# Four residual layers on one core: residual held centered, normalizations moved between engines, a new hand order

### What is the reference?

```python
x = x + _layernorm(L0_attn(_layernorm(x), ...))   # 4 blocks: linear attention, gelu MLP 128-512-128
x = x + _layernorm(L0_ffn(_layernorm(x), ...))    # dequantized 128-512-128 MLP with silu
x = x + _layernorm(L1_attn(_layernorm(x), ...))   # two gates, exponential decay, scan over the tokens
x = x + _layernorm(L1_ffn(_layernorm(x), ...))    # fp4-quantized gate, up (352 wide) and down products

def _layernorm(x, axis=-1, eps=1e-05):
    m = jnp.mean(x, axis=axis, keepdims=True)
    v = jnp.var(x, axis=axis, keepdims=True)
    return (x - m) / jnp.sqrt(v + eps)
```

### What was edited?

The residual is centered once on GpSimd (`center_res`, after the first normalization of the input), so that squares take no bias and affines no offset, and the mean is added back before the end (`restore_res`). The offset products are gone. GpSimd takes 15 of the 24 affines as one operation each (`center_h` for 5 sequences, `center_e` for 4, `center_x` for 6); VectorE keeps 2 of 14, ScalarE 7 of 10. Five more `lift_h` go from GpSimd to VectorE. VectorE's second list also loses 5 statistics and gains 2; 3 of the `copy_h` and 2 of the `magic_h` go to ScalarE. ScalarE's second list switches 14, 9 and 9 times to the exponential, gelu and silu tables, where it had 16, 11 and 11. The first steps are written out by hand too, the weight loads start two sequences later, and the split of the first weight stands further down on GpSimd. Banks and the orders of all lists are new; `keep_busy` has 13 products where it had 15.

```diff
-B_A = (4, 6, 4, 6, 4, 6, 4, 6)
+B_A = (4, 6, 4, 5, 6, 1, 0, 2)
...
                 if b == 1:
                     sp.dma_start(was[0], wa[0]).then_inc(wa_in[0], 16)
+                if b == 3:
                     sp.dma_start(w1s, w1[0]).then_inc(s["w1_in"], 16)
...
-                if n == 3:
+                if n == 4:
                     split_w1(0)
+                if n == 7:
                     constants()
...
-                step(rsqrt(ve_2[:, n, :], rs_2[:, n, :], *mean_sq(n, acc2, mv_2, summed), EPS))
-                pool.tensor_tensor(off2[:, n, :], nmu0[:, n, :], rs_2[:, n, :], ALU.mult).then_inc(s["off2_done"], 1)
+                rsqrt(ve_2[:, n, :], rs_2[:, n, :], *mean_sq(n, acc2, mv_2, summed), EPS).then_inc(s["gain2_done"], 1)
...
+            def over(ap):
+
+                return ap.unsqueeze(2).broadcast_to([P, C, P])
+
+            def center_res(n):
+
+                pool.wait_ge(s["norm_done"], n + 1)
+                pool.wait_ge(s["mu0_done"], n + 1)
+                pool.tensor_tensor(tok(row(res, n)), tok(row(res, n)), over(nmu0[:, n, :]), ALU.add)\
+                    .then_inc(s["res_centered"], 1)
+
+            def restore_res(n):
+
+                pool.wait_ge(s["x_normed"], n + 1)
+                pool.tensor_tensor(tok(row(res, n)), tok(row(res, n)), over(nmu0[:, n, :]), ALU.subtract)\
+                    .then_inc(s["res_whole"], 1)
+
+            def affine(n, dst, gain, done):
+
+                pool.tensor_tensor(tok(dst), tok(row(res, n)), over(gain[:, n, :]), ALU.mult).then_inc(s[done], 1)
...
-                    last = act.activation(row(xT, n)[:, o], src[:, o], ACT.Square, bias=bias, accum_out=acc[:, n, c:c + 1])
+                    last = act.activation(row(xT, n)[:, o], src[:, o], ACT.Square, accum_out=acc[:, n, c:c + 1])
...
-                    last = act.activation(dst[:, o], row(res, n)[:, o], ACT.Identity, bias=off[:, n, c:c + 1],
-                                          scale=gain[:, n, c:c + 1])
+                    last = act.activation(dst[:, o], row(res, n)[:, o], ACT.Identity, scale=gain[:, n, c:c + 1])
...
-                    last = dve.tensor_scalar(dst[:, o], row(res, n)[:, o], gain[:, n, c:c + 1], off[:, n, c:c + 1],
-                                             ALU.mult, ALU.add)
+                    last = dve.tensor_scalar(dst[:, o], row(res, n)[:, o], gain[:, n, c:c + 1], None, ALU.mult)
...
-            def add_o(n):
+            def add_o(n, **by):
                 dve.wait_ge(s["rso_ready"], n + 1)
+                after(dve, by)
                 scaled_sum(n, row(res, n), bank[B_O[n]], rso, row(res, n), "o_added")
```

More of the change, by code:

```diff
@@ L39 @@
 LAST = STEPS - NB
-B_A = (4, 6, 4, 6, 4, 6, 4, 6)
[L41 to L55, removed]
+B_A = (4, 6, 4, 5, 6, 1, 0, 2)
+B_H = (4, 0, 4, 6, 2, 6, 4, 0)
+B_F = ((4, 0, 4, 5), (0, 6, 2, 4), (2, 6, 4, 6), (4, 6, 0, 6), (1, 2, 0, 0), (4, 6, 4, 6), (4, 2, 5, 4), (6, 2, 1, 1))
+B_Z = (6, 4, 1, 0, 0, 6, 4, 1)
+B_Y = (4, 2, 1, 0, 0, 6, 4, 1)
+B_E = (3, 6, 2, 2, 2, 4, 6, 5)
+B_R = (3, 4, 2, 2, 6, 4, 3, 5)
+B_I = (0, 6, 1, 3, 2, 6, 2, 5)
+B_S = (1, 1, 3, 0, 3, 0, 2, 1)
+B_Q = (0, 3, 4, 1, 3, 0, 4, 0)
+B_G = ((0, 6, 0, 1), (0, 2, 1, 5), (5, 3, 1, 3), (2, 6, 1, 5), (3, 4, 3, 2), (0, 2, 0, 5), (4, 2, 1, 4), (0, 2, 2, 0))
+B_U = ((1, 3, 6, 2), (2, 0, 6, 2), (2, 5, 4, 0), (4, 3, 2, 4), (6, 5, 0, 3), (5, 6, 2, 1), (5, 0, 3, 2), (4, 3, 4, 1))
+B_T = ((1, 4, 6), (2, 5, 0), (1, 0, 1), (0, 0, 1), (1, 1, 4), (0, 1, 0), (1, 4, 1), (4, 6, 4))
+B_O = (1, 4, 3, 6, 5, 3, 1, 4)
+B_W = (6, 6, 6)
+B_V = 6
 def sandwich(nc, x, wa, wo, w1, w2, vb, wri, vecs, q1, q2, s1, s2, wgu, wd, out):
@@ L113, in sandwich @@
         acca, accd, accs, acco, acc1, acc2, acc3 = (sb(f"acc{k}", [P, NB, C]) for k in "adso123")
-        off1, off2, off3 = (sb(f"off{k}", [P, NB, C]) for k in range(3))
         stw, mvw = sb("stw", [P, 3, 6]), sb("mvw", [P, 3, 2])
@@ L381, in slot @@
                 at(sum1, 2 * t - 12)
-            for t in range(-4, 16):
+            inv_in(0); inv_in(1); inv_in(2); inv_in(3); inv_in(4); inv_in(5); sum1(0); sum1(1); inv1(0); inv1(1)
+            inv_in(6); round1(0); inv_in(7); round1(1); sum1(2); sum1(3); inv1(2); inv1(3); sum2(0); round1(2)
+            round1(3); inv2(0); sum1(4); sum2(1); sum1(5); inv1(4); inv1(5); inv2(1); round1(4); sum2(2); inv2(2)
+            round1(5); sum1(6)
+            for t in range(10, 17):
                 slot(t)
@@ L433, in inv_o, with center_h, center_e, center_x @@
                 rsqrt(veo[:, n, :], rso[:, n, :], *mean_sq(n, acco, mvo, summed), EPS).then_inc(s["rso_ready"], 1)
+            def over(ap):
[11 more added lines that the diff above has]
+                pool.tensor_tensor(tok(dst), tok(row(res, n)), over(gain[:, n, :]), ALU.mult).then_inc(s[done], 1)
+            def center_h(n, **by):
+                pool.wait_ge(s["nn_done"], n + 1)
+                after(pool, by)
+                affine(n, row(xT, n), rsg, "hp_done")
+            def center_e(n, **by):
+                pool.wait_ge(s["gain2_done"], n + 1)
+                need(pool, "e_turned", n - 1)
+                after(pool, by)
+                affine(n, xe[n % 2], rs_2, "e_normed")
+            def center_x(n, **by):
+                pool.wait_ge(s["gain3_done"], n + 1)
+                need(pool, "qx_done", n - 1)
+                if n < 2:
+                    pool.wait_ge(s["out1_done" if n == 0 else "out2_done"], STEPS - 1)
+                after(pool, by)
+                affine(n, xc[n % 2], rs_3, "x_normed")
             def lift_x(n, **by):
@@ L464, in rescale_h @@
                     .then_inc(s["hq_done"], 1)
[L466 to L469, removed]
@@ L485, in _ @@
-            rescale_h(3, hq_done=3); inv_3(7, SUM); lift_x(6); inv_o(2, SUM); rescale_x(6); lift_h(4); inv_o(3, SUM)
-            lift_x(7); rescale_x(7); rescale_h(5, hq_done=5); lift_h(6, hs_done=6); rescale_h(6); inv_o(4, SUM)
-            inv_o(5, SUM); inv_o(6, SUM); inv_o(7, SUM)
+            sum2(17); sum1(21); inv1(20); inv1(21); inv2(17); center_res(0); round1(20); sum2(18); round1(21)
+            weight(0); weight(1); center_res(2); inv2(18); sum1(22); sum2(19); sum1(23); inv1(22); inv1(23); inv2(19)
@@ new lines, in _ @@
+            round1(22); sum2(20); round1(23); weight(2); center_res(5); weight(3); weight(4); center_res(3); inv2(20)
+            center_res(1); sum1(24); sum1(25); sum2(21); inv1(24); inv1(25); round1(24); inv2(21); sum2(22)
+            center_res(7); round1(25); center_res(6); inv2(22); sum1(26); sum1(27); sum2(23); inv1(26); inv1(27)
+            round1(26); inv2(23); sum2(24); round1(27); inv2(24); sum1(28); center_res(4); sum1(29); inv1(28)
+            sum2(25); inv1(29); round1(28); inv2(25); sum2(26); round1(29); inv2(26); inv_a(0, VAR); sum1(30)
@@ new lines, in _ @@
+            inv_3(2, SUM); center_x(2); inv_d(6, SUM); inv_3(3, SUM); ratio_h(7, SUM); center_x(3); lift_x(2)
+            restore_res(0); rescale_x(2); inv_2(6, SUM); center_e(6); inv_d(7, SUM); inv_s(4, SUM); lift_x(3)
+            rescale_x(3); inv_2(7, SUM); inv_s(5, SUM); inv_3(4, SUM); restore_res(3); center_x(4)
+            rescale_h(1, hq_done=1); inv_3(5, SUM); center_x(5); lift_x(4); restore_res(4); rescale_x(4)
+            inv_o(0, SUM); rescale_h(2); inv_s(6, SUM); lift_x(5); rescale_x(5); inv_3(6, SUM); rescale_h(3)
@@ L490, in _ @@
+            inv_s(7, SUM); inv_o(1, SUM); inv_o(2, SUM); inv_3(7, SUM); lift_x(6); rescale_x(6); restore_res(5)
+            rescale_h(4); restore_res(2); restore_res(7); lift_x(7); restore_res(6); inv_o(3, SUM); rescale_h(5)
+            rescale_h(6); inv_o(4, SUM); inv_o(5, SUM); inv_o(6, SUM); inv_o(7, SUM)
         @block.scalar
@@ L618, in slot @@
                 at(exp_q, 2 * t + 6)
-            for t in range(-4, 8):
+            copy_in(0); relu_q(0); exp_q(0); copy_in(1); relu_k(0); exp_k(0); relu_q(1); copy_in(2); exp_q(1)
+            relu_k(1); copy_in(3); exp_k(1); log_z(0); exp_z(0); log_z(1); exp_z(1); gelu_table(0); gelu_a(0)
+            gelu_b(0); gelu_a(1); gelu_b(1); relu_q(2); exp_table(0); exp_q(2); relu_q(3); exp_q(3); copy_in(4)
+            scale1(0); copy_in(5); scale1(1); relu_k(2); exp_k(2); relu_k(3); copy_in(6); exp_k(3); log_z(2)
@@ L621, in _, with square @@
+            exp_q(8)
+            for t in range(2, 8):
                 slot(t)
-            def square(n, src, acc, done, off=None):
+            def square(n, src, acc, done):
                 for c in range(C):
                     o = slice(c * P, (c + 1) * P)
-                    bias = 0.0 if off is None else off[:, n, c:c + 1]
-                    last = act.activation(row(xT, n)[:, o], src[:, o], ACT.Square, bias=bias, accum_out=acc[:, n, c:c + 1])
+                    last = act.activation(row(xT, n)[:, o], src[:, o], ACT.Square, accum_out=acc[:, n, c:c + 1])
@@ L628, in square, with affine @@
                 last.then_inc(s[done], 1)
-            def affine(n, dst, gain, off, done):
```

(105 more changed lines are left out.)

363 lines of the change are left out of this document (149 added, 214 removed).

### Where does the old version spend its time?

How to read it: one execution, slowest core, us unless ns; L and a number is a source line. 1 busy time by engine, 2 the same in 40 slices (tenths; PEclk the granted TensorE clock), 3 DMA queues, 4 the chain that set the end, 5 groups by cost and what they waited for, 6 DMA issues and landing times.

```text
span 664.8 us, 8682 instructions
## 1 busy us (share of the span) xinstructions
PE 590.7 (89%) x2345; PEld 354.2 (53%) x2345; DVE 547.8 (82%) x1708; ACT 546.8 (82%) x1070; POOL 382.4 (58%) x466
## 2 busy tenths in 40 slices
PE   3569999999999999899999999999988887877874
PEld 2236556556656655455555666655454454545463
DVE  7676686787778778988777896789989999999993
ACT  2958988999899899889999988979998888974341
POOL 6253457445663747753553586785654669485452
PEclk9959999999999999999999999999998998998896
DMA  9100000000000000000000000000000000000002
GB/s 269 53 0 2 0 1 20 1 28 1 0 21 0 1 29 0 0 5 0 1 1 0 0 1 2 0 2 0 1 0 1 0 1 15 2 16 17 16 1 63
DMA packets 13104, 9.64 MB, mean 15 GB/s; under 512 B 960, under 2 KB 11648, under 8 KB 13056
## 3 DMA queue, kind: packets, MB, share of 16 engines
q1 hardware_dynamic: 13056, 9.09, 4.6%
HBM read 6.99 MB, written 2.10 MB: 14 GB/s over the span
## 4 chain that ended last, share of the span: by engine, by line
PE 39%; ACT 24%; DVE 23%; POOL 6%; issue 6%; DMA 1%; SPq 1%; POOLq 0%; DVEq 0%; ACTq 0%
PE bank L933 10%; PE bank L870 5%; ACT L573 4%; PE bank L922 3%; PE bank L924 3%; PE bank L923 3%; ACT rT L544 3%; PE bank L898 3%; PE bank L905 3%; PE bank L888 3%; PE bank L1027 2%; DVE res L1213 2%; DVE qx L1517 2%; PE bank L893 2%; PE bank L1036 2%
## 5 line engine op out<-in xcount | busy, mean ns | idle before, releaser
L922 PE MATMUL bank<-x1h,w1h 128*128 128x512 f32 x128 | 85.4, 667 | 2.8 <-DVE x1l L1363 2.2
L332 POOL TENSOR_SCALAR ve<-mv 128x4 f32<-128x4 f32 x32 | 18.8, 589 | 88.7 <-DVE mv L1350 88.2
L933 PE MATMUL bank<-rT,iT 128*128 128x512 f32 x128 | 65.4, 592 | 0.0
L933 PE MATMUL bank<-hS,iT 128*128 128x512 f32 x128 | 65.3, 593 | 0.0
L1330 DVE BATCH_NORM_STATS2 st<-bank 128x6 f32<-128x128 f32 x128 | 28.4, 285 | 33.1 <-PE bank L870 33.1
L544 ACT ACTIVATE hS<-bank,vb_sb 128x512 f32<-128x512 f32 x64 | 44.0, 687 | 13.7 <-PE bank L924 13.5
L924 PE MATMUL bank<-x1h,w1l 128*128 128x512 f32 x128 | 50.7, 396 | 0.0
L923 PE MATMUL bank<-x1l,w1h 128*128 128x512 f32 x128 | 50.6, 395 | 0.0
L1090 PE MATMUL bank<-wguT,xT 128*128 128x352 f32 x128 | 45.1, 485 | 5.3 <-DVE res L1213 1.5
L544 ACT ACTIVATE rT<-bank,vb_sb 128x512 f32<-128x512 f32 x64 | 43.7, 687 | 1.5 <-PE bank L924 1.4
L315 POOL TENSOR_TENSOR r<-a,xT 128x512 f32<-128x512 f32 x16 | 20.5, 1280 | 37.2 <-ACT a L540 37.1
(11 more groups left out here) (275 smaller groups left out, 1882.0 us busy)
## 6 DMA issues: line engine op xcount, KB each, us to landing
res<-in_x SPq DMA_DIRECT2D x8, 256.0 KB, 4.4
iT<-in_w SPq DMA_DIRECT2D x8, 256.0 KB, 3.1
out_x<-res SPq DMA_DIRECT2D x8, 256.0 KB, 2.3
iT<-in_wa SPq DMA_DIRECT2D x4, 193.5 KB, 3.2
q_sb<-in_q SPq DMA_DIRECT2D x2, 256.0 KB, 4.8
s_sb<-in_s SPq DMA_DIRECT2D x2, 256.0 KB, 5.5
iT<-in_wo SPq DMA_DIRECT2D x4, 64.0 KB, 1.8
wgu_sb<-in_wgu SPq DMA_DIRECT2D x2, 128.0 KB, 4.7
```

The source lines that it names most:

```text
L922: pe.matmul(bank[c % 2][:], hi, x1h[n % 2][:], start=True, stop=False)
L933: mm = pe.matmul(bank[2][:], w2s[n // NB % 2][:, c * P:(c + 1) * P], hq4[c][:], start=(c == 0), stop=(c == K - 1))
```

### What were the times without the change?

| | before |
|---|---|
| time, median of 3 runs | 667.6 us |
| profiled execution, its own time | 666.63 us |
| its span on the core | 664.8 us |
| TensorE (PE) busy | 590.7 us (89%) |
| VectorE (DVE) busy | 547.8 us (82%) |
| ScalarE (ACT) busy | 546.8 us (82%) |
| GpSimd (POOL) busy | 382.4 us (58%) |
| shares of the chain of work that ended last | PE 39%, ACT 24%, DVE 23%, POOL 6%, issue 6% |

### Faster or slower?

The kernel now needs 2.6% less time.

The kernel after took 650.3 us (median of 4 runs, 647.7 to 652.8) beside 667.9 us for the kernel before: a ratio of 0.974 (95% interval 0.970 to 0.979).

What follows compares the result with a forecast made beforehand. VectorE was taken to set the pace from 460 to 640 us, and TensorE to wait in the first 40 us; 10 us from the former and 3 us from the latter made 667.6 - 13, about 654.5 us, range 643 to 668 us.

Steps and rivals of the forecast that it cites:

- the two stretches named: 460 to 640 us, where VectorE is busy 171.4 of 180 us; first 40 us, where TensorE works only 17.8 us.
- The sum: 10 us from the last layers plus 3 us from the head, nothing elsewhere: 667.6 - 13, about 654.5 us.
- The step that failed in the start: First 40 us: the weight split and late weights leave the first sequences' path, worth 3 us.
- shorter by 18 us: VectorE's list: affines off nearer 18 us, five liftings added 8 us, statistics, copies and rescalings off some 8 us more.
- a cost of 8 us: Last layers: five liftings of 1.62 us come to VectorE; GpSimd gives up five of 3.17 us, 16 us.
- a little: ScalarE: small saving on squares and affines without a pointer operand, beside 8 us from six table loads saved.
- The other side: Busier GpSimd slows VectorE and delivers centered tiles late; about 672 us; chance 0.14 for slower by over 0.5%.
- the 33 forecast: GpSimd: 31 broadcast operations of about 1.06 us come to it, 33 us; it stays under its limit.

### Why was the prediction right, and where its sum was not?

**The outcome.** The forecast was 654.5 us, 13 us faster; measured are 650.3 us, 17.6 us faster (667.9 us before). The direction was right and so were the two stretches named, the start and the last layers. The sum gave 3 us to the start, which brought 9.0, and 10 us to the last layers, which brought 6 to 9 by another route. That the total lay so near is in part luck.

**The main cause is the hand-written order of the first steps.** The new start alone, put into the kernel before, took 658.8 us against 667.8 us: 9.0 us. The old start put back into the kernel after took 660.6 us, 10 us more. The old order alone, with the new loads kept, took 659.0 us, 8.7 us more than the kernel after; the old loads alone (weights issued earlier, the split of the first weight further up), with the new order kept, 653.8 us, 3.5 us more and hardly clear of the noise. Before, the regular pattern (`slot`) that fills the lists put a load of ScalarE's function table and the exponentials of the third and fourth sequence behind the layernorm of the first two, and ScalarE idled 5.46 us for it; after, the load and the first of these exponentials stand ahead of it. With the old order and the new loads the same wait is 5.49 us. The first product with the second MLP weight starts at 48.6 us instead of 57.6 us.

**The step that failed in the start** was its size: 3 us, taken from the late weights and the moved split, with the reordered lists given nothing. The row for it had been read: TensorE worked for 17.8 of the first 40 us, now for 22.7. From there on TensorE is 98 to 99% busy for 358 us, so that nothing gives the lead back; with the new start alone the later stretches kept their lengths to 0.3 us (358.2, 147.3 and 28.8 us).

**The last layers gave 6 to 9 us, not 10, and not for the reason given.** The kernel before with the new start alone is 8.5 us behind the kernel after; the kernel after with the old start is 5.8 us ahead of the kernel before timed beside it. The prediction had VectorE's list set the pace there, shorter by 18 us because 12 affines (`res * gain + offset`, four pieces each) leave it, and booked the five liftings (`lift_h`) that come to it as a cost of 8 us. The traces alone seem to bear this out: VectorE's busy time in the stretch of the gated products falls from 141.2 to 132.2 us and the stretch from 147.3 to 139.0 us. Undoing the two moves shows that it is the wrong way round. With nine of the twelve affines given back to VectorE the kernel took 651.3 us, 1.0 us more than after, within the noise. With the five liftings given back to GpSimd it took 657.6 us, 7.3 us more, although VectorE then has 8 us less to do. With both undone it took 656.3 us.

**Why the liftings count.** A lifting, a subtraction of two wide tiles, stands in the chain between the rounding and the next transposes on TensorE. On GpSimd one takes 3.18 us, on VectorE 1.62 to 1.71. With the five back on GpSimd, these transposes wait 10.4 us for GpSimd's rescaling instead of 2.8. A lifting followed by the rescaling also keeps GpSimd on its large tiles for nearly 6 us on end, in which VectorE's own operations stretch: its small scalings went from 0.28 to 0.55 us on average, one division took 3.31 instead of 1.63 us. So VectorE was busy for 131.8 us of that stretch without the five liftings and for 132.2 us with them: it won nothing from its shorter list. Which of the two, the chain or the stretched operations, costs more is open.

**The offsets.** The prediction gave them "a little". With a bias of zeros on ScalarE's squares and an offset of zeros on the affines, and the offset products (mean x gain) back on GpSimd, the kernel took 655.0 us, 4.7 us more: a biased square took 399 ns and one without 307 ns, and each normalization was released only behind its product. The shares of the two are not separated. Undone one by one, liftings, offsets and affines make 13 us, more than the 6 to 9 us that the second half gives. Each was taken out of lists ordered for it, and the change also pays for centering and restoring the residual, 16 operations of 1.2 us on GpSimd; that these explain the difference is not shown. What the new order and the banks of the second half are worth by themselves was not tried. With liftings and nine affines undone (656.3 us), they and the missing offsets together, less the centering, were 2.5 us ahead of the old second half behind the same new start (658.8 us), within the noise.

**The other side**, about 672 us if a busier GpSimd slowed VectorE's operations and delivered its tiles late, did not come, though its mechanism is in the traces. GpSimd is busy for 406.5 us instead of 382.4; its 31 new operations took 39 us, not the 33 forecast. Beside them VectorE's scans over `iT` took 1.58 us on average instead of 1.22, and with nine affines given back 1.22 again. But VectorE's scalings of 128x88 fell from 0.61 to 0.33 us (0.50 with the five liftings back on GpSimd), and the nine affines cost nothing that these runs can measure.

### What carries over to other kernels?

Where one engine is nearly full for the whole middle of a kernel, as TensorE is here, what the start saves reaches the end: look at the first waits of each engine's fixed list and put the next tiles' independent work into them. When work is shared between VectorE and GpSimd, price an operation by what GpSimd takes for it, by where it stands in the chain and by what VectorE loses beside it, not by the time that leaves VectorE's list: here five subtractions of two wide tiles in a chain were better on VectorE, although it was the busier engine, while nine affines of 1.0 to 1.6 us could go either way. And when a trace fits the forecast, undo the moves one by one before believing the reason.

### What did the runs show of the hardware?

Some of VectorE's operations wait for GpSimd's, by kind: beside a rescaling of 2.59 us on GpSimd a scaling of 128x88 took 2.21 instead of 0.20 us and ended as the rescaling ended, and a division with two operands in SBUF 3.31 instead of 1.63 us, while a reduction beside such a rescaling kept its 1.62 us. The Trainium skill, page "SBUF — State Buffer", section "Who interferes with whom", tells of one pair of ports shared by the two engines and held by one of them at a time, which an operation with two SBUF operands and a scaling may need and a reduction does not. These rows agree: 2.21 and 3.31 us against 1.62 unchanged.

On ScalarE each operand that is a column costs time of its own: squares of 128x128 took 399 ns with a bias column and 307 without, affines of the last layer 482 ns with scale and offset (kernel before) and 390 with scale alone (kernel after):

```profile
L633 ACT ACTIVATE n<-res,off,rs 128x128 f32<-128x128 f32 x20 | 8.2, 482 | 6.0 <-POOL off L429 6.0
```

```profile
L692 ACT ACTIVATE n<-res,rs 128x128 f32<-128x128 f32 x8 | 2.5, 390 | 1.5 <-POOL rs L394 1.5
```

The Trainium skill, page "ScalarE: Activation LUTs", section "What ACT_TABLE_LOAD costs", gives about 93 ns for each such operand; the 92 ns of both pairs agree. The affines of the third layer fell by less, from 493 to 436 ns.
